# Feed-forward contraction split around mixing's transposes, GpSimd's value product placed behind the norm, attention output's matmuls regrouped

## The diff under test

There are three edits. GpSimd's product EV for group i+1 waits until VectorE has written the third tile of the norm of group i. The feed-forward's contraction runs its first three slices of the hidden size before mixing's transposes and its last three behind them. The attention output does its three 128-row matmuls first, then the four 64-row ones.

```diff
@@ gpsimd, turn
                         gp.wait_ge(s["e2"], g + 1)
                         gp.wait_ge(s["v_in"], g * 2 + 2)
+                        if 0 <= i:
+                            gp.wait_ge(s["norm2"], i * 3 + 3)
                         gp.tensor_tensor(out=flat(EV[:, :, :]), in0=flat(E2[:, :, :]), in1=flat(VV[:, :, :]),
                                          op=ALU.mult).then_inc(s["ev"], 1)
@@ tensor, attention
-                    for j, (Y, r0, nr) in enumerate(((YP, 0, 8), (YX, 0, 4), (YX, 4, 4))):
-                        Y = Y[:, :, :]
-                        up = Y[:, r0:r0 + nr, :].rearrange("p r t -> p (r t)")
-                        low = Y[:, GB:ROWS, :].rearrange("p r t -> p (r t)")
-                        o = slot(ATTN)[:, j // 2, (j % 2) * 256:(j % 2) * 256 + C]
-                        pe.matmul(o, up, wo[:, 0, :], start=True, stop=False,
+
+                    def to(j):
+                        return slot(ATTN)[:, j // 2, (j % 2) * 256:(j % 2) * 256 + C]
+
+                    def flow(Y, r0, r1):
+                        return Y[:, r0:r1, :].rearrange("p r t -> p (r t)")
+
+                    for j, (Y, r0, r1) in enumerate(((YP, 0, 8), (YX, 0, 4), (YX, 4, 8))):
+                        pe.matmul(to(j), flow(Y, r0, r1), wo[:, 0, :], start=j != 1, stop=False, skip_group_check=True)
+                    for j in (1, 2):
+                        r = slice(64 * (j - 1), 64 * j)
+                        pe.matmul(to(j), flow(YX, GB, ROWS)[r, :], wo[r, 1, :], start=False, stop=True,
                                   skip_group_check=True)
-                        if j == 0:
-                            for q in (0, 64):
-                                mm = pe.matmul(o[q:q + 64, :], low[q:q + 64, :], wo[q:q + 64, 1, :],
-                                               start=False, stop=True, skip_group_check=True)
-                        else:
-                            q = 64 * (j - 1)
-                            mm = pe.matmul(o, low[q:q + 64, :], wo[q:q + 64, 1, :],
-                                           start=False, stop=True, skip_group_check=True)
+                    for r in (slice(0, 64), slice(64, P)):
+                        mm = pe.matmul(to(0)[r, :], flow(YP, GB, ROWS)[r, :], wo[r, 1, :], start=False, stop=True,
+                                       skip_group_check=True)
                     mm.then_inc(s["attn"], 1)
@@ tensor, ffn_down
-                def ffn_down(g):
-                    if g == 0:
+                def ffn_down(g, slices=range(HCH)):
+                    if g == 0 and 0 in slices:
                         pe.wait_ge(s["w1_ready"], 3 * HCH)
                     if g == END:
                         pe.wait_ge(s["h2"], END)
-                    for m in range(HCH):
+                    for m in slices:
                         pe.wait_ge(s["gelu"], g * HCH + max(m + 1, 2))
...
-                    mm.then_inc(s["downf"], 1)
+                    if HCH - 1 in slices:
+                        mm.then_inc(s["downf"], 1)
@@ tensor, the turns
                     if 1 <= i:
                         ffn_up(i - 1)
+                    if 1 <= i:
+                        ffn_down(i - 1, range(HCH // 2))
                     if 0 <= i:
                         mix_turn(i)
                     if 1 <= i:
-                        ffn_down(i - 1)
+                        ffn_down(i - 1, range(HCH // 2, HCH))
                     if 0 <= i:
                         mix_up(i)
```

## The computation

```python
h = concatenate([patches, txt], axis=1)                    # (64, 48, 192)
# L0 attention on x = layernorm(h)
k, v, sr = ln(x) @ Wk.T, ln(x) @ Wv.T, sigmoid(ln(x) @ Wr.T)
y = bi_wkv(decay / T, first / T, k, v)                     # forward and backward scans along T
x = x + sr * y @ Wo.T
z = ln(x)                                                  # mixing
x = x + sigmoid(z @ Wr_f.T) * (square(relu(z @ Wk_f.T)) @ Wv_f.T)
h = h + x
h = h + (gelu(layernorm(h) @ W0.T + b0) @ W1.T + b1)       # feed-forward, 768 wide
# L1: quantized attention, then a top-2 mixture of 8 experts (untouched)
```

## Baseline

| what | value |
|---|---|
| time, median of 3 runs | 955.64 us (953.76 to 957.48) |
| the profiled execution: its time / span | 955.82 us / 954.0 us |
| TensorE matmul busy | 728.4 us (76%) |
| VectorE busy | 657.8 us (69%) |
| ScalarE busy | 455.9 us (48%) |
| GpSimd busy | 270.4 us (28%) |
| attention output in the turn from 205 us: first weight load to the next part's | 236.13 to 239.21 us |
| weight load of mixing's transposes, that turn | starts 247.27 us, 0.66 idle before, released by hx of VectorE |
| value scan (L989), that turn | starts 249.66 us, takes 2.57 |
| small operation on the variances behind it (L904) | 1.09 us for 128x3; elsewhere 0.17 |
| the norm hx from H, three tiles (L911) | 0.94 us |

### Profiler output for the unedited kernel

The page is one execution under the profiler, slowest core; times in us unless marked ns, Lnnn a source line. Parts: engine busy times, 40 slices in busy tenths (PEclk is TensorE's granted clock), DMA queues, the critical chain, the costliest instruction groups (busy, mean ns, idle before and its releaser), DMA issues. The chain is left out here.

```text
span 954.0 us, 14471 instructions
## 1 busy us (share of the span) xinstructions
PE 728.4 (76%) x5189; PEld 559.8 (59%) x5190; DVE 657.8 (69%) x1182; ACT 455.9 (48%) x767; POOL 270.4 (28%) x224
## 2 busy tenths in 40 slices
PE   4949999999999999999455227621691699999990
PEld 3426676777677586775244116300491599999980
DVE  6899989998989894245676999788719422222225
ACT  2424545556565635335787938772530222223223
POOL 2313233240505130000003820000200366666650
PEclk8567999999999999999755555555555699999995
DMA  7200000000000000000000000000480011111117
GB/s 221 56 25 1 26 0 26 1 26 1 26 1 1 1 0 1 1 1 1 1 1 2 1 0 2 1 1 0 104 268 1 29 61 62 61 62 61 55 36 297
DMA packets 17636, 36.28 MB, mean 38 GB/s; under 512 B 4879, under 2 KB 11799, under 8 KB 17456
## 3 DMA queue, kind: packets, MB, share of 16 engines
q1 hardware_dynamic: 12304, 25.45, 8.6%
q0 software_dynamic: 5280, 10.14, 3.6%
HBM read 26.14 MB, written 10.13 MB: 38 GB/s over the span
## 5 line engine op out<-in xcount | busy, mean ns | idle before, releaser
L2242 ACT ACTIVATE xT<-PS 128x256 f32<-128x256 f32 x55 | 21.1, 384 | 155.2 <-PE PS L2188 155.2
L2215 PE MATMUL PS<-W,hT 128*128 x440 | 80.6, 327 | 0.0
L2291 DVE COPY yb<-PS 128x192 f32<-128x192 f32 x55 | 19.6, 357 | 87.8 <-PE PS L2215 87.8
L2171 POOL DMA_INDIRECT y_rows<-yb,rows_to x55 | 64.4, 1170 | 50.6 <-DVE yb L2291 35.4
L401 POOL TENSOR_TENSOR rs<-vp,neghalf 128x3 f32<-128x3 f32 x16 | 19.5, 1217 | 203.7 <-DVE vp L904 196.8
L2215 PEld LDWEIGHTS PS<-W,hT 128*128 128x128 f32 x440 | 70.2, 190 | 0.1
L574 PE MATMUL PS<-hT,wkf 96*128 96x384 f32 x192 | 66.8, 507 | 1.3 <-ACT hT L785 1.3
L2165 POOL DMA_INDIRECT xb<-x_rows,rows_from x55 | 53.9, 980 | 40.8 <-POOLq L1842 24.4
L1255 POOL TENSOR_TENSOR LA<-LA,rm 112x1152 f32<-112x1152 f32 x16 | 33.8, 2119 | 106.1 <-DVE rm L1482 106.1
L543 PE MATMUL PS<-xf,w 96*128 96x384 f32 x192 | 63.9, 489 | 0.0
L2281 DVE COPY Wb<-W 128x768 f32 x55 | 30.9, 561 | 42.4 <-issue 25.3
(11 more groups left out here) (359 smaller groups left out, 1788.8 us busy)
## 6 DMA issues: line engine op xcount, KB each, us to landing
yk<-y_rows SPq DMA_DIRECT2D x8, 576.0 KB, 7.4
W<-in_w SPq DMA_DIRECT2D x1, 3072.0 KB, 20.9
LA<-in_patches SPq DMA_DIRECT2D x7, 384.0 KB, 3.1
x_rows<-X SPq DMA_DIRECT2D x4, 576.0 KB, 19.3
out_dram<-H SPq DMA_DIRECT2D x4, 576.0 KB, 4.1
hc<-in_text SPq DMA_DIRECT2D x8, 192.0 KB, 2.3
W<-in_w SPq DMA_DIRECT2D x2, 768.0 KB, 9.9
W<-in_w SPq DMA_DIRECT2D x2, 512.0 KB, 13.9
```

Source lines behind the costliest of these rows:

```text
L2171: gp.indirect_dma_start(Y_rows, bass.IndirectOffsetOnAxis(blocks["to"][:, b:b + 1], 0), yb[:, b % 2, :], None, bounds_check=2 * B * T - 1, ...
L2215: mm = pe.matmul(PS[:, 6 + par, 0:C], hT[:, par, m * P:(m + 1) * P], W2[:, bass.ds(e * 4 + m, 1), :].rearrange("p a n -> p (a n)"), start= ...
```

## Measured

Run time stayed within half a per cent, up by 0.35%.

The kernel after takes 958.94 us (median of 20 runs, 956.49 to 961.81), beside 955.93 us for the kernel before in the same rounds. The ratio is 1.0035, with a 95% interval of 1.0024 to 1.0046: about 3.3 us slower, while the two medians differ by 3.0. The runs of the kernel after lie in two clusters of ten, up to 958.28 us and from 959.60; its profiled execution (959.6 us) is of the upper one. It has a span of 957.8 us against 954.0.

The account below looks back on a forecast made before the run. It took the path through VectorE's scans, moments, inverses and squares to end each turn, TensorE almost level. +3 us in six turns and -2.5 in the seventh and last group gave +0.5 to +1: 956.3 us, range 950.5 to 961.5.

Parts of the forecast that it names:

- The two paths: First-stage turns of 43.4 us: nearly gapless TensorE and a path through VectorE, GpSimd and ScalarE end almost together; the latter ends last.
- The sum of a turn: In six turns, moments, GpSimd's inverses and squares come about 0.5 us later each turn.
- -1.9 for the norm: VectorE's norm in mixing: with GpSimd's product held, it ends about 1.9 us earlier.
- +2.2 for the wait on the product: After the sum scan takes the port, GpSimd's product of 2.26 us follows, and VectorE's value scan must wait for it.
- +1.2 for the value scan behind the first D1 product: VectorE's value scan may lose another 1.2 us to GpSimd's next product at the shared port.
- -0.9 for the small operation on the variances: Behind the value scan, a small operation no longer waits for GpSimd (1.09 against 0.17), returning about 0.9 us.
- One port, used in turns: Port shared by VectorE and GpSimd: exclusive for a whole instruction; a product begun beside a scan takes 3.46 us, alone 1.30.
- Six turns: First stage: moments, inverses and squares about 0.5 us later in six turns, +3 us; TensorE's savings are off the path there.
- The seventh turn and the last group: No later group's norm gates the seventh turn's squares; there and in the last group TensorE's savings count, about -2.5 us together.
- the covered wait for the norm: TensorE in mixing: the split feed-forward contraction covers its wait for hx, under 0.66 us.

## Looking back

### Why the prediction was right, and where it was off

**The main cause.** GpSimd's wait for the norm is what made the kernel slower: put alone on the kernel before, it gave 1.0043 times the time (1.0026 to 1.0059) and the same late turns of 43.90 us as the full change; taken out of the full change, it left turns of 43.4 us and 0.9987 times the time (0.9974 to 1.0000). It freed the norm (2.82 to 0.96 us), but the product (EV, which the value scan reads) then lost the port that the two engines share to VectorE's scan of sums and took 4.41 us instead of 2.26, and VectorE stood idle for 2.09 us until the value scan could begin.

**The two paths.** The prediction said that a turn's end is set by VectorE's value scan, a later group's moments, GpSimd's inverses, ScalarE's norm and the squares that TensorE's contraction reads, and not by TensorE, though it had almost no gaps. That held. With TensorE's edits alone the turns kept 43.4 us, and TensorE waited 1.16 us for the fourth of ScalarE's squares, which its contraction in mixing reads.

**The sum of a turn.** It said about +0.5 us: -1.9 for the norm, +2.2 for the wait on the product, +1.2 for the value scan behind the first D1 product (GpSimd's product after the scan of sums), and -0.9 for the small operation on the variances. These four add to +0.6, or 3.6 in six turns, where the prediction went on with 3. Measured on that path were -1.86, +2.09, +1.13 and -0.92, which sum to 0.44, and a turn longer by 0.51 us. Each term held within 0.11 us; taken from start to start instead of by durations and gaps, the same four steps give 0.50.

**One port, used in turns.** GpSimd's products don't overlap here with VectorE's norm, its scans, or its small operations on 128x3: whichever instruction begins first runs at its own length and the other is longer by the rest of it, 2.26 us against 4.41 for the same product. VectorE's moments do overlap with them: they took 0.88 us beside a D1 product that had begun before them. The Trainium skill, in "SBUF — State Buffer", section "Who interferes with whom", says that a VectorE instruction with two SBUF inputs contends with a GpSimd instruction that reads SBUF, and that the loser fully blocks. The traces agree for the scans: the product that begins behind a scan ends 2.06 us after the scan does, against 2.26 us for the product that was there first. Putting both D1 products behind the value scan, on top of the full change, showed that this other order wins nothing either: the scan fell from 3.70 to 2.61 us, a tiny operation rose to 1.28 us, and late turns were 43.94 us.

**Six turns: +3 forecast, +3.70 measured.** Turns 1 to 5 gave 0.51 to 0.52 us each, 2.56 in all; turn 0 gave 1.14. So the agreement with +3 is closer for the usual turns (0.51 each) than for the total, and 0.6 us of the 3.70 is something that the prediction hadn't in it. That extra goes with TensorE's clock. The weight loads of mixing's contraction in turn 0 in the timeline of the kernel before:

```profile
88.80 5.82 PEld L594 LDWEIGHTS PS<-wvf,kf 128*128 128x128 f32 x36 [0.23 <-ACT kf L805]
```

The window around them, same kernel (columns: from:to and length in us, busy us of PE, PEld, DVE, ACT and POOL, then granted clock, DMA share, GB/s):

```profile
88.80:94.60 5.80, 5.80 (x37) 5.80 (x37) 5.76 (x25) 5.21 (x12) 0.00 (x0) 1.00 0.01 3
```

The same weight loads in the timeline of the kernel after:

```profile
87.10 0.61 PEld L467 LDWEIGHTS PS<-ident,hn 128*96 128x96 f32 x6 [1.41 <-issue]
...
89.46 7.43 PEld L598 LDWEIGHTS PS<-wvf,kf 128*128 128x128 f32 x36 [1.75 <-ACT kf L811]
```

And the window around them in the kernel after:

```profile
89.40:96.90 7.50, 7.44 (x36) 7.44 (x37) 6.65 (x29) 5.26 (x13) 0.00 (x0) 0.77 0.01 2
```

TensorE stood idle for 1.41 us, for a reason that the profile doesn't name, and for 1.75 us until the fourth square was there. Then part of the contraction ran at half clock, 1.2 instead of 2.4 GHz (granted 0.50 from 90 to 92 us, 1.00 again from 94 us, 0.77 in the mean), and its loads took 7.43 us instead of 5.82. With the wait alone they took 8.41 us in turn 0, behind idle stretches of 2.12 and 1.75 us; with TensorE's edits alone 5.82, behind one of 1.19. No run held the clock fixed, so the share of the clock in the 1.14 us is read from the traces and not tested. The Trainium skill, in "TensorE: Matmul & The Clock Gate", section "What's actually happening", has the array at 1.2 GHz when it has been idle and at 2.4 GHz when busy. The rows fit that, with the fall behind the idle stretches and not in them: from 86 to 88 us TensorE was busy for 0.84 us at a granted 1.00, from 90 to 92 us for 2.00 at 0.50.

**The seventh turn and the last group: -2.5 forecast, -0.40 measured.** This is the step that failed. The prediction took that no other wait would hold TensorE there, so that its savings (the attention output fell from 3.08 to 2.17 us of weight loads, 239.03 to 241.20) and the covered wait for the norm would count in full. The kernel before waits in that turn for the norm:

```profile
333.66 0.61 PEld L465 LDWEIGHTS PS<-ident,hx 128*96 128x96 f32 x6 [1.93 <-DVE hx L911]
```

The kernel after waits as long for VectorE's sum of the group before it, and once more, for the last norm:

```profile
350.23 0.75 DVE L1026 TENSOR_TENSOR H<-x2b,PS 128x576 f32<-128x576 f32 x1
...
351.03 1.92 PEld L590 LDWEIGHTS PS<-wrf,hT 96*128 96x128 f32 x12 [1.93 <-DVE H L1026]
...
368.43 0.61 PEld L467 LDWEIGHTS PS<-ident,hx 128*96 128x96 f32 x6 [1.82 <-DVE hx L917]
```

In the kernel after, VectorE was also later there than it had been, by the same held product: that sum starts 16.92 us after mixing's inverse (350.23 less 333.31) instead of 16.24 (345.63 less 329.39). With TensorE's edits alone, where the product isn't held, this stretch gained 1.07 us (135.37 to 134.30), still under half of the forecast, and the new waits were there as well:

```profile
346.10 0.75 DVE L1024 TENSOR_TENSOR H<-x2b,PS 128x576 f32<-128x576 f32 x1
...
346.90 1.92 PEld L588 LDWEIGHTS PS<-wrf,hT 96*128 96x128 f32 x12 [1.26 <-DVE H L1024]
...
364.29 0.61 PEld L465 LDWEIGHTS PS<-ident,hx 128*96 128x96 f32 x6 [1.81 <-DVE hx L915]
```

With GpSimd's wait alone the stretch took 134.97 us, the same as with the full change. So beside the wait TensorE's edits gained nothing even here: with the wait alone, too, TensorE waits there for VectorE's sum (1.11 us) and for the last norm (0.91 us).

In the profiled executions the kernel after is 3.8 us longer, where +0.6 was forecast. Of the difference of 3.2, about 2.1 lies in this term, 0.7 in the six turns (turn 0 above all) and 0.5 in the start and the rest of the program, for which no run shows a cause. That the measured time still lies within the range of 950.5 to 961.5 us owes more to its width than to this term.

### What to carry to other kernels

When VectorE and GpSimd share work on SBUF, count the port's occupied time along the path and ask who waits for whom after the move; holding back the product helped the norm by 1.9 us and cost the scan behind it 3.2, of which 0.9 came back later. A saving on an engine that already arrives as another path ends is worth nothing in that loop, however full the engine looks: find the wait that will appear. In a turn where the old gate is absent, look for the next wait of the same engine before booking the saving. Where an engine's clock differs between executions, compare stage by stage: in one profiled execution here the choice of experts, which no edit touched, took 2.6 us less, with the granted clock at 0.97 in a stretch where it was 0.50 in another.

### What the runs showed of the hardware

When both engines had instructions ready, they alternated: in the full change the first D1 product ran 1.30 us, the value scan went next, and GpSimd's second D1 product, begun at 254.06 right behind the first, took 3.60 us. GpSimd didn't keep the port over two instructions in a row. Operations of 128x3 weren't spared: 0.16 us became 1.28 behind a D1 product. VectorE's moments weren't slowed: they took 0.88 us beside a D1 product, as elsewhere. Grouping the attention output's matmuls by row count left three gaps of 0.23 to 0.28 us in TensorE's weight loads where there had been six of 0.22 to 0.28, and saved 0.91 us a turn on that engine.
